# Sign pieces dealt out by work item, an output projection split around the last eighth of the FFN, and the silu of z moved to the second pass

### Which function is being tuned?

```python
xz = einsum('bld,ed->bel', xn, in_proj_w); x, z = xz[:, :4096], xz[:, 4096:]
x = silu(causal_conv4(x) + conv_b)
dt_lo, B, C = split(x @ x_proj_w.T)            # 128, 16, 16
delta = softplus(dt_lo @ dt_proj_w.T + dt_proj_b)
h = h * exp(delta * A) + delta * B * x         # scan over tokens, 16 states per channel
y = (sum_n h * C + x * D) * silu(z)
attn = y @ out_proj_w.T
xq = round_to_int8_levels(rms_norm(xn))
ffn = (silu(xq @ sign(W_g).T) * (xq @ sign(W_u).T)) @ sign(W_d).T
out = x_in + attn + ffn
```

### What does the change do?

Three edits. The pieces due at a step are summed from weights by the kind of the item in the step before: 23/20 of a piece for z, 24/20 (first eighth) or 17/20 for gate/up, 46/20 (first eighth) or 54/20 for down, 30/20 for a step with no item. "oa" of the first half of the tokens goes ahead of the last eighth, with other operand slots for that eighth. z is evicted with a copy, stored as bf16 before its silu, and the silu is applied after the reload in the second pass, over 128x2048 at a time.

```diff
-for k in range(8):
+for k in range(7):
     ITEMS += ffn(k)
-ITEMS += [("oa", p, m) for p in range(2) for m in range(16)] + [("ob", 0, m) for m in range(16)]
+ITEMS += [("oa", 0, m) for m in range(16)] + ffn(7) + [("oa", 1, m) for m in range(16)]
+ITEMS += [("ob", 0, m) for m in range(16)]
...
+def sign_schedule():
+
+    due, d, left = [], EARLY_SIGNS, 0
+    for g in range(SP):
+        kinds = [ITEMS[n] for n in at_slot(g - 1)] if g else []
+        kind, k = (kinds[0][0], kinds[0][1]) if kinds else ("none", 0)
+        left += {"z": 23, "gu": 24 if k == 0 else 17, "dn": 46 if k == 0 else 54, "none": 30}[kind]
+        d, left = min(N_SIGN, d + left // 20), left % 20
+        due.append(d)
+    return due
+
+
+SIGNS_DUE = sign_schedule()
+assert SIGNS_DUE[SP - 4] == N_SIGN
+
+
 def signs_due(g):
-    if g < 0:
-        return EARLY_SIGNS
-    if g < 64:
-        d = EARLY_SIGNS + (g + 1) * 61 // 64
-    elif g < 97:
-        d = EARLY_SIGNS + 61 + (3 * (g - 63)) // 2
-    elif g < 112:
-        d = EARLY_SIGNS + 110 + 2 * (g - 96)
-    else:
-        d = 192 + (7 * (g - 111)) // 5
-    return min(N_SIGN, d)
+    return EARLY_SIGNS if g < 0 else SIGNS_DUE[g]
...
-Q_SLOT = 2
+def q_slot(k):
+    return 1 if k == 7 else 2
+
+
+def p_slots(k):
+    return (2, 0) if k == 7 else (0, 1)
...
-for k in range(1, 8):
+for k in range(1, 7):
     add_load(2, "q", k % 4, DONE[INDEX["gu", k - 1, 31]])
-add_load(2, "yg", 0, DONE[INDEX["gu", 7, 31]])
-add_load(0, "yg", 1, DONE[INDEX["dn", 7, 15]])
-add_load(1, "yg", 2, DONE[INDEX["dn", 7, 15]])
-add_load(2, "yg", 3, SUB_AT[INDEX["oa", 0, 15], 0])
+add_load(2, "yg", 0, DONE[INDEX["gu", 6, 31]])
+add_load(0, "yg", 1, DONE[INDEX["dn", 6, 15]])
+add_load(1, "q", 3, DONE[INDEX["dn", 6, 15]])
+add_load(1, "yg", 2, DONE[INDEX["gu", 7, 31]])
+add_load(2, "yg", 3, DONE[INDEX["dn", 7, 15]])
...
                 e.wait_ge(S["y"], k + 1)
-                e.wait_ge(S["zl"], 16 * (k + 1))
+                e.wait_ge(S["zg"], k + 1)
                 e.tensor_tensor(ybuf[:], ybuf[:], zl, ALU.mult).then_inc(S["gate"], 1)
...
-            def silu_z(n, s):
+            def evict_z(n, s):
...
-                e.activation(zs[:, z % 2, s * T:(s + 1) * T], gemm_bank(BANK[n, s]), AF.Silu).then_inc(S["ze"], 1)
+                e.activation(zs[:, z % 2, s * T:(s + 1) * T], gemm_bank(BANK[n, s]), AF.Copy).then_inc(S["ze"], 1)
+
+            def silu_z(k):
+
+                e.wait_ge(S["zl"], 16 * (k + 1))
+                e.activation(zl, zl, AF.Silu).then_inc(S["zg"], 1)
...
                 for k in at_slot(g - 1):
                     if ITEMS[k][0] == "z":
                         for s in range(2):
-                            silu_z(k, s)
+                            evict_z(k, s)
                     if ITEMS[k][0] == "gu":
                         silu_g(k)
                     if ITEMS[k][0] == "dn":
                         evict_out(k, 0)
+                if n == 5 and KDI <= i < 2 * KDI:
+                    silu_z(i - KDI)
                 if g + 1 < G:
                     exps(g + 1)
```

More of the change, by code:

```diff
@@ L328 @@
     NEEDS[INDEX[part[:3]], part[3]] = k
-for k in range(8):
+for k in range(7):
     NEEDS[INDEX["gu", k, 0], 0] = 4 + k
-for part, k in ((("oa", 0, 0, 0), 12), (("oa", 0, 0, 1), 13), (("oa", 1, 0, 0), 14), (("oa", 1, 0, 1), 15),
+for part, k in ((("oa", 0, 0, 0), 11), (("oa", 0, 0, 1), 12), (("gu", 7, 0, 0), 13), (("oa", 1, 0, 0), 14),
+                (("oa", 1, 0, 1), 15),
                 (("ob", 0, 0, 0), 16), (("ob", 0, 0, 1), 17), (("ob", 0, 0, 2), 18), (("ob", 0, 0, 3), 19)):
@@ L377, in build_program @@
              "ct0 ct1 ct2 ct3 dtp sp dlt da xcl dx dst0 dst1 dxst dl0 dl1 dxl0 dxl1 dbx exp scan hc ns yev yhst "
-             "yhl yha zl y gate ygst ze zst0 zst1 silu p ev acc0 acc1 init sld0 sld1 sgn sst0 sst1").split()
+             "yhl yha zl zg y gate ygst ze zst0 zst1 silu p ev acc0 acc1 init sld0 sld1 sgn sst0 sst1").split()
     with contextlib.ExitStack() as ctx:
@@ L487, in p_unit @@
         def p_unit(k, u):
-            return x_slot(u // 16, u % 16)
+            return x_slot(p_slots(k)[u // 16], u % 16)
         def stage_of(e):
@@ L835, in moving @@
                 if kind == "gu":
-                    return [x_slot(Q_SLOT, k) for k in range(16)]
+                    return [x_slot(q_slot(a), k) for k in range(16)]
                 if kind == "dn":
```

### What does the profiler show before the change?

How to read it: one execution, slowest core, us unless ns; L and a number is a source line. 1 busy time by engine, 2 the same in 40 slices (tenths; PEclk the granted TensorE clock), 3 DMA queues, 4 the chain that set the end, 5 groups by cost and what they waited for, 6 DMA issues and landing times.

```text
span 5040.9 us, 63454 instructions; the slowest of 8 cores (5009.3 to 5040.9 us)
## 1 busy us (share of the span) xinstructions
PE 4653.6 (92%) x21076; PEld 2086.6 (41%) x21504; DVE 4208.0 (83%) x2437; ACT 3232.4 (64%) x3022; POOL 524.8 (10%) x889
## 2 busy tenths in 40 slices
PE   6989978899998899999999999999999999999999
PEld 3434433344443344444444444444444444444434
DVE  7876468788997899899899999999999999989800
ACT  5655578899996898699689456456446446533311
POOL 1111100000001000100100111110110010011111
PEclk9999989999999999999999999999999999999999
DMA  9877988888668767766866688543453453369976
GB/s 240 198 173 166 224 214 198 209 201 207 217 208 246 224 202 229 241 207 204 254 214 202 216 186 183 160 134 117 138 138 117 134 142 117 130 171 193 186 139 101
DMA packets 317056, 930.11 MB, mean 185 GB/s; under 512 B 47040, under 2 KB 112320, under 8 KB 307008
## 3 DMA queue, kind: packets, MB, share of 16 engines
q0 software_dynamic: 123200, 422.63, 37.6%
q1 hardware_dynamic: 193536, 503.38, 31.9%
HBM read 787.33 MB, written 251.27 MB: 206 GB/s over the span
## 4 chain that ended last, share of the span: by engine, by line
PE 60%; ACT 11%; DMA 11%; issue 9%; DVE 8%; SPq 0%; ACTq 0%; DVEq 0%; POOL 0%; POOLq 0%
PE PG L861 53%; PE PY L911 5%; DVE xb L1071 3%; DMA dnf<-early 3%; DMA guf<-early 3%; ACT early L1252 2%; DMA zsp<-stage 2%; ACT dA L1317 2%; DVE xb L1066 2%; ACT L1269 1%; ACT L1317 1%; ACT early L1296 1%; DMA big<-ygsp 1%; ACT early L1299 1%; ACT small L1269 1%
## 5 line engine op out<-in xcount | busy, mean ns | idle before, releaser
L861 PE MATMUL PG<-big,ring 128*128 128x512 bf16 x17749 | 4077.3, 385 | 202.2 <-ACT small L1269 47.0
L861 PEld LDWEIGHTS PG<-big,ring 128*128 128x128 fp8e4 (+1 forms) x18128 | 1783.7, 99 | 2389.5 <-issue 342.4
L1071 DVE TENSOR_TENSOR_SCAN xb<-dA,xb 128x2048 bf16<-128x2048 f32 x512 | 2263.1, 4420 | 204.2 <-ACT dA L1317 203.2
L1317 ACT ACTIVATE dA<-mid,a_sb 128x2048 f32<-128x2048 bf16 x512 | 1023.2, 2000 | 92.6 <-DVE xb L1071 87.6
L1080 DVE TENSOR_TENSOR xb<-xb,tab 128x2048 bf16<-128x2048 bf16 x512 | 624.0, 1219 | 0.1
L1283 ACT ACTIVATE stage<-PG 128x512 f32<-128x512 f32 (+1 forms) x160 | 108.7, 679 | 739.0 <-PE PG L861 604.9
L911 PE MATMUL PY<-xb,identb 128*128 128x512 bf16 x2010 | 514.8, 382 | 44.1 <-DVE xb L1080 41.6
L1269 ACT ACT_TABLE_LOAD x256 | 328.4, 1283 | 302.4 <-PE PG L861 297.0
L1252 ACT ACTIVATE early<-early 128x1024 fp8e4<-128x1024 f32 x384 | 395.4, 1045 | 186.8 <-DMA guf<-early 102.6
L1066 DVE TENSOR_TENSOR xb<-mid,tab 128x2048 bf16<-128x2048 bf16 x384 | 465.1, 1211 | 6.3 <-DVE mid L1050 6.1
L1317 ACT ACT_TABLE_LOAD x320 | 410.6, 1283 | 59.5 <-DVE xb L1071 54.4
(11 more groups left out here) (83 smaller groups left out, 1730.7 us busy)
## 6 DMA issues: line engine op xcount, KB each, us to landing
early<-wgu SPq DMA_DIRECT2D x256, 512.0 KB, 6.1
ring<-guf POOLq DMA_DIRECT2D x256, 512.0 KB, 5.3
ring<-win POOLq DMA_DIRECT2D x128, 512.0 KB, 8.6
early<-wd SPq DMA_DIRECT2D x128, 512.0 KB, 5.7
ring<-dnf POOLq DMA_DIRECT2D x128, 512.0 KB, 5.8
guf<-early SPq DMA_DIRECT2D x256, 128.0 KB, 6.2
mid<-xsp SPq DMA_DIRECT2D x64, 512.0 KB, 7.3
outT<-stage POOLq DMA_DIRECT2D x128, 256.0 KB, 6.2
```

Source lines behind the costliest of these rows:

```text
L861: mm = e.matmul(out, w[:, o + k * 128:o + (k + 1) * 128], rhs[k], start=(k == 0), stop=(k == len(rhs) - 1))
L1071: e.tensor_tensor_scan(xb[:, g % 4, :], dA[:, g % 2, :], xb[:, g % 4, :], 0.0, ALU.mult, ALU.add).then_inc(S["scan"], 1)
L1317: e.activation(dA[:, g % 2, :], delta[:, i % 2, :], AF.Exp, scale=a_sb[:, i % KDI, s:s + 1]).then_inc(S["exp"], 1)
```

### How long did it take before?

| | value |
|---|---|
| time, median of 3 runs | 5055.91 us (5053.67 to 5546.42) |
| profiled execution: time, span | 5042.46 us, 5040.9 us |
| cores, spans | 5009.3 to 5040.9 us |
| TensorE matmul busy | 4653.6 us (92%) |
| VectorE busy | 4208.0 us (83%) |
| ScalarE busy | 3232.4 us (64%) |
| granted TensorE clock, mean of core 2 | 0.971 |
| chain that ended last | PE 60%, ACT 11%, DMA 11%, issue 9%, DVE 8% |

### What was expected?

The prediction had TensorE, VectorE and ScalarE run 512 scan steps nearly in lockstep; -60 - 50 + 110 - 5 = -5 us gave 5050 us, range 4965 to 5135 us, with chance 0.75 within 2%.

### Faster or slower?

The edit cost 1.6% of the run time.

The changed kernel is slower: its time is 1.016 of the kernel before, with a 95% interval of 1.0116 to 1.0204, so about 80 us more. Its two runs took 5140.09 and 5131.35 us. The profiled one (5140.09 us) has a span of 5138.5 us on its slowest core, against 5040.9 us before. (On this chip one die's cores run at a lower clock in some executions; such runs are left out of every ratio here, and where only such an execution was profiled, blocks are read from the less affected die and no time of the whole kernel is given.)

A forecast was written before the change was run, and what follows sets the result against it.

The forecast's parts named there:

- the z stage: First-pass z stage: about 140 us of ScalarE work leave with the silu table loads; 590 becomes about 530 us, -60 us.
- the gate/up blocks: First-pass gate/up blocks: about 0.5 sign pieces fewer a step; 10 to 15 us a block come off, -50 us over four.
- the down blocks: First-pass down blocks take the moved sign pieces: +50 us for each of two blocks, +10 us for the first.
- the rest: Output projection split and silu of z in the second pass, where ScalarE is half idle: about -5 us together.
- a third piece in a step must wait out a transfer: Down blocks, two buffers, 2.7 pieces a step asked: 46 pieces at 4 us each make about 185 us.
- 4.7 us a piece for the first block: First down block: read as 160 us for 34 pieces; at that price both later blocks reach 216 us, kernel about 5110.
- the forecast itself had said of such steps: Scan steps with gate/up work: each costs VectorE about 7.7 us, and what is won above that is little.
- the bound named in the forecast: z stage: TensorE's 521 us and a DMA share of 0.85, with 0.2 sign pieces more a step, take over.

### Why was the prediction wrong?

Forecast was 5050 us, no change, as the balance of -60 us in the z stage, -50 us in the gate/up blocks, +110 us in the down blocks and -5 us for the rest. The kernel took 1.016 of the time before (1.0116 to 1.0204), about 80 us more, at the upper end of the range (4965 to 5135 us) and by the ratio just above it. What failed is the size of the terms: all four were taken too favourably, and the misses add up. The largest is the gate/up term, -50 us forecast and -18 us measured.

**The main cause of the loss** is the sign schedule. It moves sign pieces from gate/up steps, where they cost little, into down steps, where a step gets up to three pieces with only two buffers. ScalarE runs in program order: it waits out trips of 5.5 us for the piece's load and for the store that frees its output buffer, and the Exp of the next scan step waits behind it. The second and third down block (17 scan steps each, with the down items of one eighth) went from 133 us each to 189 and 192 us, the first from 151 to 173 us, +137 us in all. With the old schedule put back and the rest of the change kept, the kernel took 0.9938 of the kernel before (0.9904 to 0.9971); with the schedule as the only change it took 1.0279 (1.0247 to 1.031).

**The down blocks** were the step that was nearly right. Its mechanism, that a third piece in a step must wait out a transfer, was found: with ScalarE's added work but without the transfers the second block took 133 us, while one load in flight instead of two (the stores held back with them), with no added byte or work, lengthened it by 24 to 29 us. What it did not say is that the wait begins earlier: with at most two pieces a step, 33 in the block, the block took 148 us, and ScalarE waited 44.1 us there. The size was forecast as +50, +50 and +10 us and measured as +56, +59 and +22. That the first two came out close is partly luck. The forecast was 46 pieces at 4 us each; there are 43, at 4.4 us each, and the two errors nearly cancel. Its 4.7 us a piece for the first block was a misreading too, 160 us for 34 pieces, where the block took 151 us for 31. That block was taken for little because it was said to have two pieces a step already; it had 31 in 17 steps, and the step to 37 cost 22 us.

**The gate/up blocks** are a term that was mis-sized. Their ScalarE busy time went down (from 261 to 247 us in the second one), and 10 to 15 us a block were forecast to come off. Measured: 6, 7 and 7 us less in three and 2 us more in the fourth, -18 us for all, not -50. VectorE was busy 260 us in the second block in both kernels, of 284 us and then of 277. Work taken from ScalarE, when VectorE is busy 92% of the same stretch, had little left to give, as the forecast itself had said of such steps before it sized them too generously.

**The z stage** was forecast at -60 us and gave -36 (590 to 554 us). The table loads did go: the forecast put them at about 140 us of ScalarE work, 128 loads of 1.283 us are 164 us, and with the later silu of z as the only change ScalarE's busy time there fell by 168 us. The stage then took 550 us, with TensorE busy 507 us and a DMA share of 0.94: the bound named in the forecast took over, but at 550 us and not at 530. The 0.2 more pieces a step added a few us: 547 us with the old schedule, 554 with the new, where ScalarE waited 50.0 us for sign transfers in this stage. A table load lasted 1283 ns, as in the Trainium skill, "ScalarE: Activation LUTs", section "What ACT_TABLE_LOAD costs". That section adds a drain of about 1.38 us to each. In the timeline of the kernel before, an activation ended at 1001.38 us, the load started at 1001.39 and the next activation at 1002.69, 1.30 us later, so no such drain stood around it.

**The second pass** was forecast, with the split of the output projection, at -5 us. It gave +18 us on these cores (+11 in the mean of all eight), and the end of the span -4. The split is worth nothing that the runs can tell (0.9938 with it, 0.9945 without). The late silu of z costs time, though ScalarE is busy only 739 of 1319 us there. The forecast read half-idle ScalarE as free. But each silu stands ahead of an Exp in ScalarE's program, half of them with a table load before and after, and the scans of the second pass waited 84.2 us for their Exp, against 43.1 us before. About 12 us of the growth lie in two stretches of 34 steps.

Why the sum failed is therefore that the two gains together were 54 us and not 110, the loss was 137 us and not 110, and the rest was +14 us and not -5. What stays open is how the wait and the traffic share the price of a piece. Copies of the same bytes beside the old schedule, with nobody waiting for the copies, also brought the second block to 185 us, but at a trip of 11.6 us and a DMA share of 0.91, where the changed kernel had 5.5 us and 0.78; there too ScalarE waited 88.1 us for its sign pieces. With at most two pieces a step, 33 in the block, it ran at a share of 0.88 and 265 GB/s, so the changed kernel's 0.78 and 232 GB/s is not what the DMA engines can carry at most. Three buffers in place of two, the direct remedy for the wait, were not tried.

### What carries over to other kernels?

Work that an engine does on prefetched pieces has two prices: its own time, and, when pieces are asked for faster than the buffers come round, a wait in program order for everything behind it. Before moving such work to where the engine looks idle, take one round of a buffer (the engine's work on a piece and the trip of the transfer that refills or frees it), divide it by the number of buffers, and compare it with the spacing asked for. Here a round was 6.97 us, or 3.5 us a piece with two buffers; 2.7 pieces in a step of 7.8 us ask for one every 2.9 us. This is a limit and no forecast: 43 pieces at 3.5 us would be 150 us (an estimate), and the block took 189; at two pieces a step, one every 3.9 us, 15 us were already lost. Idle share says where an engine has time, not where its transfers have; work put on a half-idle engine is free only if nothing urgent stands behind it in that engine's program, as the late silu of z shows; and time freed on one engine is worth only the gap to the next busiest one in the same stretch.

### What did the runs show of the hardware?

At this load a transfer of 128 KB (5.6 us) landed no sooner than one of 512 KB (5.5 us). The trip of 512 KB moved with the load on the DMA engines: 4.7 us at a share of 0.69, 5.5 at 0.78, 5.7 at 0.82, 6.2 at 0.88, and 11.6 at 0.91, where the HBM-to-HBM copies ran beside. A high share does not double it by itself: in the z stage, with the later silu of z as the only change, the share was 0.94 and the trip 7.4 us. So the doubling came with those copies; what in them makes it was not separated.

One silu of 128x2048 between two Exps took 4.5 us of ScalarE here: 1.91 us of its own and a table load of 1.28 us on either side.
